# First layer of a four-layer graph kernel: rank-one and row terms as one product over nine rows

## The edit

- `mix`, `input_sums`, the two fp32 products for each row (`relation_mix`) and `weighted_sums` go away. In their place each row has one fp32r product over nine rows (`rank_one`), of `fac_t` (si of both batches and a one, in high and low parts, transposed by `turn_factors`) with `rhs` (the right factors in high and low parts, made by `other_factor`).
- The left factor `lhs` of the right-hand side is made by VectorE (`factors`, `row_factors`), and TensorE multiplies it by W after a product that puts the bias in. ScalarE copies the high part (`rhs_high`), and VectorE takes the low part.
- VectorE's add of a row now adds x (from `xq`) in place of `row`.
- Order: in pairs 1 to 3 five hops stand open before the first rank-one product; VectorE makes four maxima (pair 1: seven masks), then `row_factors`, one maximum, `other_factor`, and the rest; five adds and then five statistics. In pair 0 three hops stand open.
- The number of weighted blocks that TensorE sums is now a parameter of each pair; it is four, as before.
- Two maxima move from the end of pair 3 into the stage of the squares. The load of the Chebyshev bias and the weights of the convolution move to later places.

```diff
-        SQ_MAXIMA = (1, 2, 5, 7, 0, 0, 0, 2, 3, 7, 0, 3, 1, 3, 0, 0)
-        MAXIMA_BEFORE = 4 * NB - 2
+        SQ_MAXIMA = (1, 2, 5, 7, 1, 1, 0, 2, 3, 7, 0, 3, 1, 3, 0, 0)
+        MAXIMA_BEFORE = 4 * NB - 4
...
+        PARTS = (4, 4, 4, 4)
...
-            def input_sums(p):
-
-                b = bank("mix", p)
-                pe.wait_ge(freed["a"], order[place["x", p, S - 1, 1]])
-                for s in range(S):
-                    for half in range(2):
-                        last = nc.tensor.matmul(ring[:, b, s * D:(s + 1) * D],
-                                                x_sum[:, s, half:half + 1].to_broadcast([P, P]), w0[:, 0:D],
-                                                start=(half == 0), stop=(half == 1))
-                ready(last, "mix", p)
+            def turn_factors(p):
+
+                pe.wait_ge(fac_made, p + 1)
+                if p > 0:
+                    pe.wait_ge(fac_done, p)
+                for g in range(3):
+                    n = min(3, NB - 3 * g) * 32
+                    last = nc.tensor.transpose(att[0:n, 2, g * P:(g + 1) * P],
+                                               fac_plain[:, 3 * g * 32:3 * g * 32 + n], ident[:])
+                last.then_inc(fac_turned, 1)
...
-            def weighted_sums(p):
-                pe.wait_ge(u_copied, p + 1)
+            def other_factor(p):
+
+                pe.wait_ge(bias_made, 1)
+                if p > 0:
+                    pe.wait_ge(rhs_done, p)
+                to = att[0:PLACES, 1, 0:S * D].rearrange("p (s d) -> p s d", s=S)
+                nc.tensor.matmul(to, ident[:, 0:PLACES], bias0[:].unsqueeze(1).broadcast_to([P, S, D]),
+                                 start=True, stop=False, skip_group_check=True)
+                pe.wait_ge(lhs_made, p + 1)
                 for s in range(S):
-                    last = nc.tensor.matmul(att[:, 1, s * D:(s + 1) * D],
-                                            u_sb[:, s:s + 1].to_broadcast([P, P]), w0[:, 0:D], start=True, stop=True)
+                    last = nc.tensor.matmul(to[:, s, :], lhs[:, s, :, :].rearrange("p g c -> p (g c)"), w0[:, 0:D],
+                                            start=False, stop=True, skip_group_check=True)
                 last.then_inc(sum_ready, 1)
...
-            def relation_mix(p, ib):
+            def rank_one(p, ib):
                 b = place["row", p, ib] % RING
                 if ib == 0:
-                    pe.wait_ge(freed["d"], order[place["mix", p]])
-                for s in range(S):
-                    last = nc.tensor.matmul(ring[:, b, s * D:(s + 1) * D], x_t0(p)[:, s, ib * P:(ib + 1) * P],
-                                            mix[:, s, :], start=False, stop=(s == S - 1))
-                ready(last, "row", p, ib)
+                    pe.wait_ge(fac_done, p + 1)
+                    pe.wait_ge(rhs_done, p + 1)
+                rows = slice(32 * (ib % 3), 32 * (ib % 3) + RANKS)
+                ready(nc.tensor.matmul(ring[:, b, 0:S * D], fac_t[rows, ib // 3, :], rhs_r[rows, :],
+                                       start=False, stop=True), "row", p, ib)
...
-                for ib in range(0, 6, 2):
+                for ib in range(4):
                     relation_hop(p, ib)
-                    relation_hop(p, ib + 1)
-                    if ib == 2:
-                        weighted_inputs(p)
-                    relation_mix(p, ib)
-                    relation_mix(p, ib + 1)
-                    if ib == 2:
-                        weighted_sums(p)
+                    if ib == 1:
+                        turn_factors(p)
+                weighted_inputs(p)
+                other_factor(p)
+                relation_hop(p, 4)
+                for ib in range(5):
+                    rank_one(p, ib)
+                relation_hop(p, 5)
+                rank_one(p, 5)
...
+            def rhs_high(p):
+                act.wait_ge(sum_ready, p + 1)
+                nc.scalar.activation(rhs_r, att[0:PLACES, 1, 0:S * D], ACT.Copy).then_inc(rhs_hi_done, 1)
...
+            def row_factors(p):
+
+                dve.wait_ge(mix_in, 32)
+                dve.wait_ge(lhs_begun, p + 1)
+                dve.wait_ge(u_ready, p + 1)
+                for s in range(S):
+                    last = nc.vector.scalar_tensor_tensor(
+                        out=lhs_rows[:, s, :, :, 2], in0=lhs_rows[:, s, :, :, s], scalar=gb[:, 0:1],
+                        in1=att[:, 0, s:s + 1].unsqueeze(1).broadcast_to([P, 3, 3]), op0=ALU.mult, op1=ALU.add)
+                last.then_inc(lhs_made, 1)
+
+            def other_factor(p):
+
+                dve.wait_ge(flagged, 2)
+                dve.wait_ge(rhs_hi_done, p + 1)
+                nc.vector.scalar_tensor_tensor(out=rhs_r, in0=rhs, scalar=flags[0:PLACES, 1:2],
+                                               in1=att[0:PLACES, 1, 0:S * D], op0=ALU.mult, op1=ALU.add).then_inc(rhs_done, 1)
...
+            def relation_add(p, ib):
                 u = place["row", p, ib]
                 dve.wait_ge(unit_ready, u + 1)
                 nc.vector.tensor_tensor(pair_of(p)[:, ib, :, :], ring[:, u % RING, 0:S * D].rearrange("p (s d) -> p s d", s=S),
-                                        row[:], ALU.add).then_inc(freed["d"], 1)
-                dve.wait_ge(freed["d"], order[u])
+                                        pair_of(p)[:, ib, :, :], ALU.add).then_inc(freed["d"], 1)
+
+            def relation_stats(p, ib):
+                dve.wait_ge(freed["d"], order[place["row", p, ib]])
...
                 else:
-                    maximum(S * (p - 2), 0, 7 if p == PAIRS - 2 else NB)
-                sums(p)
-                for ib in range(6):
-                    relation(p, ib)
+                    maximum(S, 0, 4)
+                    row_factors(p)
+                    maximum(S, 4, 5)
+                    other_factor(p)
+                    maximum(S, 5, NB)
+                for ib in range(5):
+                    relation_add(p, ib)
+                for ib in range(5):
+                    relation_stats(p, ib)
+                relation(p, 5)
...
-                if p == PAIRS - 1:
-                    maximum(S + 1, 4, 6)
```

More of the change, by code:

```diff
@@ L104, in gnn_kernel @@
         gb = sb("gb", [P, 1])
-        g_i = sb("g_i", [P, 1])
         bias0 = sb("bias0", [P, D])
-        bias2 = sb("bias2", [P, D])
         w2 = sb("w2", [P, 3, D])
-        w3 = sb("w3", [P, 4, D])
-        s_j = sb("s_j", [P, NB, S, 1])
+        w3_plain, w3_r = twice("w3", 4 * D)
+        w3 = w3_plain[:].rearrange("p (k d) -> p k d", k=4)
+        s_ij = sb("s_ij", [P, NB, S, 2])
         x_sum = sb("x_sum", [P, S, 2])
[L112 to L115, removed]
+        row_plain, row_r = twice("row", S * D)
+        y_t = row_plain[:].rearrange("p (s d) -> p s d", s=S)
+        lhs = sb("lhs", [P, S, 3, 32])
+        fac_r = sb("fac_n", [P, NB * 32], F32R)
+        flags = sb("flags", [P, 2])
         turned, turned_r = twice("turned", 4 * P)
@@ L150, in gnn_kernel @@
         TILES = 4
+        RANKS, PLACES = 9, 3 * 32
+        fac_plain = fac_r[:].bitcast(F32)
+        fac_n = fac_plain.rearrange("p (n c) -> p n c", n=NB)
+        fac_nr = fac_r[:].rearrange("p (n c) -> p n c", n=NB)
+        fac_t = w3_r[0:PLACES, 0:3 * P].rearrange("p (g c) -> p g c", g=3)
+        rhs_r = row_r[0:PLACES, :]
+        rhs = rhs_r.bitcast(F32)
+        bias2 = lhs[:].rearrange("p s g c -> p (s g c)")[:, 0:D]
+        lhs_rows = lhs[:, :, :, 0:RANKS].rearrange("p s g (a b) -> p s g a b", b=3)
         def pair_of(p):
@@ L269, in gnn_kernel @@
             unit_v(0, (s,))
-        unit("d", "mix", 0)
         for ib in range(4):
             unit_at(ib)
-        for ib in range(0, NB, 2):
+        for ib in range(NB):
             unit("d", "row", 0, ib)
-            unit("d", "row", 0, ib + 1)
-            if ib == 0:
+            if ib == 2:
                 unit("a", "wt")
-                unit_at(4)
-            if ib == 2:
+            if ib == 3:
                 unit("a", "wsd")
[L281 to L284, removed]
+            if 2 <= ib < 6:
+                unit_at(ib + 2)
+            if ib == 5:
                 unit_x(1, 0)
@@ L383, in gnn_kernel @@
         u_ready = sem("u_ready")
-        u_copied = sem("u_copied")
+        prepared = sem("prepared")
+        flagged = sem("flagged")
+        bias_made = sem("bias_made")
+        fac_made = sem("fac_made")
+        fac_turned = sem("fac_turned")
+        fac_done = sem("fac_done")
+        lhs_begun = sem("lhs_begun")
+        lhs_made = sem("lhs_made")
         sum_ready = sem("sum_ready")
-        sum_done = sem("sum_done")
+        rhs_hi_done = sem("rhs_hi_done")
+        rhs_done = sem("rhs_done")
         mv0_ready = sem("mv0_ready")
@@ L522, in _ @@
             shift_to_row(6)
+            sp.wait_ge(sum_ready, PAIRS)
+            sp.dma_start(bias2, b_cheb.partition_broadcast(P)).then_inc(bias_in, 16)
             sp.wait_ge(at_saved, 32 * NB)
@@ L533, in _ @@
```

(145 more changed lines are left out.)

18 lines of the change are left out of this document (5 added, 13 removed).

## What the kernel has to compute

```python
# x: (8, 1024, 128); adj: (1024, 1024)
sj = inputs @ w_j
si = inputs @ w_i
res = si[:, :, None] + sj[:, None, :] + relation[None] * w_r + g_b
agg = jnp.einsum('bij,bjd->bid', res, inputs)
return agg @ weight + bias
...
x = _layernorm(x + _L0_gnn_ref(...))   # first layer, relation = adj
x = _layernorm(x + _L1_gnn_ref(...))   # attention masked by adj
x = _layernorm(x + _L2_gnn_ref(...))   # Chebyshev, two hops
x = _layernorm(x + _L3_gnn_ref(...))   # three hops
```

## Where the time went without the edit

| what | value |
|---|---|
| time, median of three runs | 863.23 us (862.28 to 863.68) |
| the profiled execution's own time | 862.41 us |
| its span | 860.3 us |
| granted clock of TensorE | 0.997 |
| TensorE (PE) busy | 845.1 us, 98% |
| VectorE (DVE) busy | 556.9 us, 65% |
| ScalarE (ACT) busy | 287.4 us, 33% |
| GpSimd (POOL) busy | 178.1 us, 21% |

### One profiled run, no edit

One profiled execution on the slowest core, in us unless ns is written; L12 is line 12 of the kernel. 1 busy time (PEld: TensorE's weight loads), 2 busy tenths in 40 slices (PEclk: granted clock), 3 DMA queues, 4 the chain that ended last, 5 costly groups with the idle time before them and its releaser, 6 DMA issues.

```text
span 860.3 us, 14993 instructions
## 1 busy us (share of the span) xinstructions
PE 845.1 (98%) x6131; PEld 792.9 (92%) x6131; DVE 556.9 (65%) x1374; ACT 287.4 (33%) x588; POOL 178.1 (21%) x238
## 2 busy tenths in 40 slices
PE   8999999999999999999999999999999999999996
PEld 7999999989888899999999999999988888888885
DVE  4577588998899976787678768551433244335555
ACT  5152625264262352425452544342123133210000
POOL 4144425141242530231023102210110000002222
PEclk9999999999999999999999999999999999999998
DMA  7533324055666795200210000000940000490123
GB/s 267 137 136 129 118 98 149 26 216 177 228 238 243 238 310 166 69 8 1 75 50 26 1 1 2 1 2 1 288 105 1 1 1 1 129 248 15 33 66 98
DMA packets 80595, 88.09 MB, mean 102 GB/s; under 512 B 3760, under 2 KB 68336, under 8 KB 79504
## 3 DMA queue, kind: packets, MB, share of 16 engines
q1 hardware_dynamic: 70144, 53.32, 21.0%
q0 software_dynamic: 9664, 33.69, 11.1%
q10 hardware_dynamic: 720, 0.13, 0.1%
HBM read 54.53 MB, written 32.60 MB: 101 GB/s over the span
## 4 chain that ended last, share of the span: by engine, by line
PE 75%; DVE 14%; DMA 5%; ACT 3%; issue 1%; POOL 1%; SPq 0%; POOLq 0%; DVEq 0%; ACTq 0%
PE ring L749 16%; PE att L698 11%; PE ring L773 10%; PE ring L810 9%; PE ring L647 9%; PE ring L712 5%; PE ring L718 3%; DVE r_plain L1338 3%; DVE r_plain L1335 3%; DVE unwanted_plain L1316 2%; PE ring L785 2%; PE ring L796 2%; PE ring L674 2%; PE ring L656 1%; ACT r_plain L1038 1%
## 5 line engine op out<-in xcount | busy, mean ns | idle before, releaser
L749 PE MATMUL ring<-r,at_hi 128*128 128x256 f32 x1024 | 191.8, 288 | 0.0
L749 PEld LDWEIGHTS ring<-r,at_hi 128*128 128x128 f32 x1024 | 159.0, 192 | 0.0
L749 PE MATMUL ring<-r,at_lo 128*128 128x256 f32 x512 | 144.9, 283 | 0.0
L698 PE MATMUL att<-h_ext_plain,r_plain 128*128 128x129 f32 x1024 | 122.4, 276 | 1.7 <-ACT r_plain L1038 1.3
L698 PEld LDWEIGHTS att<-h_ext_plain,r_plain 128*128 128x128 f32 x1024 | 118.3, 192 | 3.5 <-ACT r_plain L1038 3.1
L1038 ACT ACTIVATE r_plain<-r_plain,e_d 128x1024 f32<-128x1024 f32 x64 | 73.4, 1150 | 101.1 <-DVE r_plain L1338 101.1
L749 PEld LDWEIGHTS ring<-r,at_lo 128*128 128x128 f32 x512 | 97.9, 191 | 0.0
L647 PE MATMUL ring<-r,at_hi 128*128 128x256 f32 x512 | 94.4, 286 | 0.5 <-DVE xq L1297 0.3
L1616 POOL TENSOR_TENSOR neg_m<-mv,minus_t 128x8 f32<-128x8 f32 x24 | 13.0, 540 | 359.6 <-DVE mv L1365 170.4
L1316 DVE CUSTOM_DVE_ANT_0 unwanted_plain<-r_plain 128x1024 bf16<-128x1024 bf16 x64 | 84.1, 1315 | 1.4
L773 PE MATMUL ring<-at_hi,r 128*128 128x512 f32 x256 | 82.2, 395 | 0.4
(11 more groups left out here) (152 smaller groups left out, 1446.2 us busy)
## 6 DMA issues: line engine op xcount, KB each, us to landing
r_plain<-shift_row SPq DMA_DIRECT2D x8, 1024.0 KB, 5.3
plain_kept<-r POOLq DMA_DIRECT2D x16, 512.0 KB, 5.0
square_kept<-r POOLq DMA_DIRECT2D x32, 256.0 KB, 4.0
r_plain<-in_adj_dram SPq DMA_DIRECT2D x8, 512.0 KB, 8.9
transposed_kept<-at_hi POOLq DMA_DIRECT2D x8, 512.0 KB, 4.3
transposed_kept<-at_lo POOLq DMA_DIRECT2D x8, 512.0 KB, 4.9
r_plain<-dst_row SPq DMA_DIRECT2D x8, 512.0 KB, 4.1
r_plain<-in_adj_dram POOLq DMA_DIRECT2D x8, 512.0 KB, 5.0
```

The lines of the kernel that those rows point to most:

```text
L698: last = nc.tensor.matmul(att[:, k0, k * (D + 1):(k + 1) * (D + 1)], pt(g)[:, (b0 + k) * P:(b0 + k + 1) * P], h_ext[:, b % S, jb, :], star ...
L749: nc.tensor.matmul(ring[:, b, 0:S * D], a[:, jb, ib * P:(ib + 1) * P], z(hop, lo)[:, jb, :], start=(jb == 0 and n == 0), stop=False)
```

## Measured

The edit cost 0.73% of the run time.

The changed kernel takes 869.72 us (median of four runs, 867.81 to 870.94) against 863.06 us before: ratio 1.0073, interval 1.0061 to 1.0086. It is 6.7 us slower, where 6.6 us less was forecast. The profiled execution took 867.81 us, its span is 865.9 us.

The account below looks back on a forecast made before the run. The prediction took TensorE to set the time: 19.5 us removed and 8.7 added give 10.8 us less, minus 4.2 us of waits, so 6.6 us gained. It forecast 856.6 us, between 852.5 and 860.5.

Parts of the forecast that it names:

- 10.8 us less of it: Net work on TensorE: 19.5 us of products removed, 8.7 us of products and transposes added.
- 4.2 us of new waits: TensorE waiting for VectorE: 1 us before the left factor over the pairs, 2.6 us in the last pair, 0.6 in the third.
- the small product: One fp32r rank-one product of 256 columns for each row, at hop pace: 0.12 us each, 3.8 us for 32.
- the way to the other side: Short-row products and held banks cost TensorE near 0.3 us for each of 32 rows, giving 866 us; slower had 0.06.
- The wait ahead of hop 5 for the first add: Five open rows fill all banks, so hop 5 needs VectorE's first add: 2.6 us in the last pair, 0.6 in the third.

## Looking back

### Why the prediction was wrong

The prediction took TensorE's work as the time: 10.8 us less of it, 4.2 us of new waits, so 6.6 us faster. The kernel became 6.7 us slower (869.72 against 863.06 us). Two steps failed, of nearly the same size: it put no delay at the start of the first pair, and it priced the small product by its columns.

**The main cause: VectorE's new small instructions stand ahead of the first hop, and wait for GpSimd.** The prediction counted nothing for the start of the first pair. There VectorE makes the factors before the low parts of transposed adj. A subtraction of 16 elements for each partition took 1.79 us and two additions of 9 elements 1.96 us while GpSimd was weighing x; placed behind GpSimd's work they took 0.19 and 0.24 us. The low parts free the PSUM banks that the transposes of adj need, so TensorE stood for 3.60 us, and its granted clock then was 0.50 for a stretch (20 to 22 us), with 11 products in place of 19. The first hop began at 21.30 us in place of 18.96. With the factors of this pair made after the low parts it began at 17.63 us, the clock stayed at 1.00, and the kernel took 864.46 us, 5.3 us less than the changed kernel.

The Trainium skill, SBUF — State Buffer, "Who interferes with whom", states that a VectorE instruction with two SBUF inputs contends with a GpSimd instruction that reads SBUF, and that one with at most one SBUF input doesn't, unless it runs in a mode that uses both ports. The traces agree for two inputs in SBUF (1.79 and 1.88 us) and for the old VectorE instructions with one input in PSUM (0.34 and 0.47 us beside the same GpSimd work). With the factors made later, a cast of 16 elements with one SBUF input took 1.69 us while GpSimd was in the middle of a sum, and 0.18 us where it started just ahead of GpSimd; no run shows which mode it ran in. What was tried is the order: no run moved or removed GpSimd's work, so that GpSimd holds VectorE up is read from the traces. What the clock cost is only bounded: at most 1.7 us by estimate for the fall that the profile shows, and more in other runs (mean clock 0.993 to 0.996 in the four runs of the changed kernel, 0.997 to 0.999 in those of the kernel before).

**The second cause: the price of the rank-one product.** The prediction priced it at 0.12 us for each row, the pace of hop products, 3.8 us in all. It reads nine rows of its operands where its neighbours read 128, and a single one starts 0.21 us after the product ahead and holds the next for 0.31 us: 0.28 us more than priced, 14 times, 3.9 us. The runs of five overlap and cost no more than priced. With the same product over all 128 rows both distances were 0.12 us, and the kernel took 865.02 us, 4.7 us less. The prediction named a cost near 0.3 us for each row as the way to the other side, which was the right price, but for all 32 rows, and it left this out of its sum. The Trainium skill, TensorEngine Tiling (Array Packing), "Key Properties", says that a change of tiling mode drains TensorE, and that different tiles run in parallel. The trace agrees with both, if a product over nine rows is such a change: 0.28 us for a single product, and five starts within about 0.2 us where they stand together.

**Both together turn the sign.** With both removed the kernel took 859.65 us against 862.68 before (ratio 0.9967), 10.1 us less than the changed kernel; alone they gave 5.3 and 4.7. The changed kernel's four runs spread over 3.1 us, so such differences are good to about 1 us: the profiled spans fell by 8.0, 4.6 and 2.9 us. The wide product takes in factors of other rows, so its sums are not those of the reference: 859.65 us shows where the time went, and is not yet a kernel to use. The late factors change no result.

**What was right.** Less work on TensorE. In the second pair, by the distances of starts, the products that went away took 4.75 us, and those that came took 2.3 us with the wide product, the short wait for the left factor in it; the forecast has 4.9 and 2.5. The wait ahead of hop 5 for the first add, forecast as 2.6 us in the last pair and 0.6 in the third, was 2.51 and 0.66 us. Moving the maxima behind row 5 removed it and the kernel became 2.1 us slower still (871.85 us): VectorE has the same work, and waits of 1.7, 1.5 and 1.0 us stood further on. So this term was right in size, and this order didn't give it back.

**What is missing from the rest.** The wide product with late factors gained 3.0 us, not the 6.6 forecast. Three things stand in the profile, and the first two weren't tried. The removed sums of the inputs had covered the time between the values and the low parts that the first hop reads: with them gone TensorE waits 1.4 us there (three times, in all), and it didn't wait there before. Ahead of two hops it waits 0.43 and 0.67 us for a copy of ScalarE, which it didn't before either. And from the start of the squares to the second Chebyshev pair this kernel takes 214.06 us against 211.61 before, so 2.5 us are given back where VectorE has hardly any room. The change itself put two more maxima there, 2.5 us of VectorE's work, for which the prediction counted nothing. Leaving out these two, with the late factors and the nine-row product, shortened the stretch from 213.36 to 212.24 us. With them VectorE's first low parts of the Chebyshev layer wait a second time for the store of a square, 1.7 to 2.0 us; before the change, and without the two maxima, they wait only once. What the rest comes from stays open.

### What to carry to other kernels

- When work moves from TensorE to another engine, read what that engine does ahead of the first thing that TensorE needs. A small instruction is priced by its neighbours too: beside a GpSimd instruction, a VectorE instruction of 16 elements with both inputs in SBUF took 1.79 us in place of 0.19 here, and a cast of 16 elements 1.69 in place of 0.18.
- A product over few rows between products over 128 rows isn't priced by its columns. Put such products together, or give them all 128 rows, with zeros in those that must not count. The second was measured here for its time alone, without the right sums.
- Removed TensorE work may have covered a wait, and a saving only passes through stretches in which the other engines have room. Add up their work in the stretch before counting it.

### What was not expected of the hardware

- The clock after a wait. TensorE's idle time of 3.60 us ended at 18.82 us; the granted clock was 0.68 from 18 to 20 us, 0.50 in the next 2 us, and 0.97 after that. It fell in this place in all three profiles in which the factors stand ahead of the low parts (idle times of 3.60, 3.35 and 3.62 us), and in none of the four with late factors, nor before. Behind waits of 2.3 to 2.5 us it fell in some profiles and not in others. The runs with the late factors at a mean clock of 0.998 took 862.25 to 863.25 us, and those at 0.993 to 0.996 took 863.67 to 866.70. With the wide rank-one product alone the relation is weaker: 865.16 us both at 0.997 and at 0.993, but 868.41 us at 0.989.
- Products over nine rows on different partitions (0, 32, 64) start nearly together: five take 0.50 us to the modelled end of the last, and one alone 0.38.
